# A graph convolution with its first third rebuilt: root, bias, column sums and low parts moved

**Profile.** One profiled execution on the slowest core, in us unless ns is written; L12 is line 12 of the kernel. 1 busy time (PEld: TensorE's weight loads), 2 busy tenths in 40 slices (PEclk: granted clock), 3 DMA queues, 4 the chain that ended last, 5 costly groups with the idle time before them and its releaser, 6 DMA issues.

```text
span 137.6 us, 3391 instructions
## 1 busy us (share of the span) xinstructions
PE 112.6 (82%) x1379; PEld 91.1 (66%) x1379; DVE 106.3 (77%) x198; ACT 62.5 (45%) x217; POOL 10.8 (8%) x33
## 2 busy tenths in 40 slices
PE   0325699428999999999999999999999999999400
PEld 0214378316898888888879888888888888667300
DVE  1979997778478799998999999999996438412491
ACT  4469935990553323657219046280553766100000
POOL 7438700000000000000000000000000000000000
PEclk9999999995599999999999999999999999999985
DMA  3998359970000000270000000000000000000087
GB/s 99 356 396 271 86 187 344 402 292 5 0 0 0 0 5 0 19 291 5 0 0 5 0 5 0 0 10 0 5 0 0 5 2 5 5 5 0 7 324 286
DMA packets 6066, 11.76 MB, mean 85 GB/s; under 512 B 392, under 2 KB 776, under 8 KB 6047
## 3 DMA queue, kind: packets, MB, share of 16 engines
q1 hardware_dynamic: 5854, 10.91, 22.7%
q0 software_dynamic: 192, 0.59, 1.3%
HBM read 9.40 MB, written 2.10 MB: 84 GB/s over the span
## 4 chain that ended last, share of the span: by engine, by line
PE 70%; DVE 15%; ACT 6%; DMA 3%; issue 2%; SPq 1%; DVEq 0%; ACTq 0%
PE ps_a L866 14%; PE ps_g L828 13%; PE ps_g L879 11%; PE ps_g L880 11%; PE ps_g L878 11%; DVE xn L625 3%; DMA xn<-in_x_dram 3%; PE ps_m L975 2%; DVE w_lo L361 2%; PE ps_g L876 2%; DVE stats L354 2%; PE ps_m L821 2%; DVE h0t_lo L368 1%; ACT sup_hi L703 1%; ACT h L640 1%
## 5 line engine op out<-in xcount | busy, mean ns | idle before, releaser
L440 DVE TENSOR_TENSOR oh_lo<-iota,pairs 128x3072 f16<-128x3072 f16 x16 | 28.0, 1751 | 2.3 <-PE ps_a L866 1.3
L681 ACT ACTIVATE c_junk<-ps_a 128x128 f16<-128x128 f32 x64 | 16.6, 291 | 27.2 <-DVE at_lo L497 27.2
L879 PE MATMUL ps_g<-sup_lo,at_hi 128*128 128x512 f32 x64 | 25.3, 396 | 0.0
L880 PE MATMUL ps_g<-sup_hi,at_lo 128*128 128x512 f32 x64 | 25.3, 396 | 0.0
L878 PE MATMUL ps_g<-sup_hi,at_hi 128*128 128x512 f32 x64 | 25.3, 396 | 0.0
L866 PEld LDWEIGHTS ps_a<-words,oh_lo 128*128 128x128 f16 x768 | 20.6, 96 | 2.1 <-issue 2.1
L866 PE MATMUL ps_a<-words,oh_lo 128*128 128x48 f16 (+1 forms) x768 | 21.4, 184 | 0.0
L485 DVE TENSOR_TENSOR words<-oh_se,w_de 128x1536 f16<-128x1536 f16 x16 | 15.2, 949 | 0.0
L681 ACT ACTIVATION_READ_ACCUMULATOR c_junk<-ps_a 128x1 f32 x64 | 14.3, 224 | 0.0
L828 PE MATMUL ps_g<-w_hi,h0t_lo 128*128 128x512 f32 x32 | 10.6, 460 | 4.1 <-DVE h0t_lo L368 4.1
L880 PEld LDWEIGHTS ps_g<-sup_hi,at_lo 128*128 128x128 f32 x64 | 12.0, 188 | 2.9
(11 more groups left out here) (152 smaller groups left out, 144.1 us busy)
## 6 DMA issues: line engine op xcount, KB each, us to landing
w_gW<-in_L_gnn_gW_dram SPq DMA_DIRECT2D x3, 1024.0 KB, 5.5
xn<-in_x_dram SPq DMA_DIRECT2D x4, 512.0 KB, 4.4
w_W<-in_L_gnn_W_dram SPq DMA_DIRECT2D x2, 1024.0 KB, 6.9
out_dram<-xn SPq DMA_DIRECT2D x8, 256.0 KB, 2.4
w_W<-in_L_gnn_gWs_dram SPq DMA_DIRECT2D x1, 1024.0 KB, 12.9
dst_flat<-in_dst_dram SPq DMA_DIRECT2D x1, 132.0 KB, 2.2
w_flat<-in_edge_weight_dram SPq DMA_DIRECT2D x1, 132.0 KB, 2.2
src_flat<-in_src_dram SPq DMA_DIRECT2D x1, 132.0 KB, 2.1
```

Source lines behind the costliest of these rows:

```text
L440: v.tensor_tensor(oh_lo[:, b].rearrange("p c (k two) -> p c k two", two=2), in_pairs(iota_16[:, :]).broadcast_to([P, HC, P // 2, 2]), cols ...
L681: a.activation(c_junk[:, s, :].rearrange("p (b d) -> p b d", b=2), ps_a[:, par].rearrange("p b (s d) -> p b s d", s=MT)[:, :, s], ACT.Copy ...
L879: mm(o, at_hi[:, par, s, :], sup_lo[:, s, :], start=False, stop=False)
L880: last = mm(o, at_lo[:, par, s, :], sup_hi[:, s, :], start=False, stop=s == MT - 1)
```

**Old kernel.**

| engine | busy us | share of the span | instructions |
|---|---|---|---|
| TensorE | 112.6 | 82% | 1379 |
| VectorE | 106.3 | 77% | 198 |
| ScalarE | 62.5 | 45% | 217 |
| GpSimd | 10.8 | 8% | 33 |

**Task.**

```python
h = jnp.maximum(_layernorm(x, axis=-1), 0.0)          # x: 1024 x 512
def gcn(h, W, b, act):
    support = h @ W                                    # 512 x 512
    msg = adj_vals[:, None] * support[src]             # first 16384 edges
    agg = jax.ops.segment_sum(msg, dst, num_segments=N)
    return act(agg + b)
h = gcn(feat, W0, b0, jax.nn.relu)
h = gcn(h, W1, b1, lambda x: x)
...
pooled = jax.ops.segment_sum(h, graph_ids, num_segments=G) / counts
g = jax.nn.sigmoid(pooled)[graph_ids]
z = jax.nn.relu(g @ gW1 + gb1)
z = jax.nn.relu(z @ gW2 + gb2)
z = jax.nn.relu(z @ gW3 + gb3)
return x + (z + (g @ gWs + gbs))
```

**Modification.** The inverse root is no longer applied in the normalisation (which now only subtracts the mean and takes the relu) but as the scale when a support tile leaves PSUM. The x tile 0 and W0, in two halves, are loaded ahead of the weights of the edges. The root of a mean-free row being positive, the relu commutes with it. The bias, scaled, is written into the aggregation's bank by ScalarE instead of two rows of products. The high parts of a block are written by eight activations that also return the column sums, where they were two activations and eight more for the sums; they carry the weight scale, which is undone after the aggregation. For the first two blocks (`SUB = 2`) TensorE subtracts the high part in the bank and ScalarE copies the rest out. The four low parts of W0 are all VectorE's (GpSimd had two), and the order of work on three engines is new.

```diff
-    TINY = 2.0 ** -100
+    TINY = 2.0 ** -60
+    SUB = 2
...
             sp.dma_start(dst_flat[:, :], ...
+            sp.dma_start(xn[:, 0:2, :], xv[:, 0:2, :]).then_inc(s_x[0], 16)
+            sp.dma_start(w_sb["W0"][:, 0:2, :], wv[:, 0:2, :]).then_inc(s_w0, 16)
+            sp.dma_start(w_sb["W0"][:, 2:4, :], wv[:, 2:4, :]).then_inc(s_w0b, 16)
             sp.dma_start(w_flat[:, :], ...
-            for m in range(0, MT, 2):
-                if m == MT // 2:
-                    sp.dma_start(w_sb["W0"][:, :, :], ...
-                if m == MT - 2:
-                    sp.wait_ge(s_std, 1)
+            for m in range(2, MT, 2):
                 sp.dma_start(xn[:, m:m + 2, :], ...
...
-            for f in range(FT // 2):
-                pool.wait_ge(s_w0hi, f + 1)
-                pool.tensor_tensor(w0_lo[:, f, :], ...
# VectorE
+            def sup_low(m):
+                dve.wait_ge(s_suphi, m + 1)
+                v.scalar_tensor_tensor(sup_lo[:, m, :], ps_g[:, m % 2, :], rstd[:, m:m + 1],
+                                       sup_hi[:, m, :].bitcast(F32), ALU.mult, ALU.subtract).then_inc(s_suplo, 1)
...
-                v.scalar_tensor_tensor(at_lo[:, par, :, d], ps_a[:, par, b, :]...,
-                                       w_unscale[:, :], at_hi..., ALU.mult, ALU.subtract).then_inc(s_atlo, 1)
+                v.tensor_tensor(at_lo[:, par, :, d], ps_a[:, par, b, :]...,
+                                at_hi..., ALU.subtract).then_inc(s_atlo, 1)
...
+            aggregates(0)
+            v.tensor_scalar(ntn[:, 0, 0:2], mv[:, 0:2, 1], EPS, None, ALU.add).then_inc(s_var, 1)
+            weight_tops()
+            statistics(2)
+            statistics(3)
+            means(2)
+            h0t_low(0)
+            for f in range(FT):
+                w0_low(f)
+            h0t_low(1)
+            inverse_root(0)
+            statistics(4)
+            statistics(5)
+            means(4)
+            sup_low(0)
+            h0t_low(2)
+            weight_scale()
+            edge_sources()
+            sup_low(1)
+            h0t_low(3)
+            edge_destinations()
+            edge_weights()
...
+            range_check()
+            inverse_root(1)
+            h0t_low(4)
+            sup_low(2)
...
                 onehot_lo(0, 0, False)
                 sup_low(3)
                 h0t_low(5)
+                onehot_lo(1, 1, False)
+                factors(0)
+                sup_low(4)
+                h0t_low(6)
+                weighted(0, 0)
+                h0t_low(7)
+                sup_low(5)
                 weighted(1, 1)
                 onehot_lo(2, 0, True)
+                sup_low(6)
                 weighted(2, 0)
                 onehot_lo(3, 1, True)
+                sup_low(7)
                 weighted(3, 1)
                 factors(1)
-                for i in range(3, NG):
+                for i in range(2, NG):
                     for b in range(2):
                         onehot_lo(2 * i + b, b, True)
                         weighted(2 * i + b, b)
-                    for b in range(2):
-                        at_low(2 * i - 2 + b, (i - 1) % 2, b)
+                    if i > SUB:
+                        for b in range(2):
+                            at_low(2 * i - 2 + b, (i - 1) % 2, b)
# ScalarE
-            a.activation(h0[:, m % 2, :], xn[:, m, :], ACT.Relu, bias=negm[:, m:m + 1],
-                         scale=rstd[:, m:m + 1]).then_inc(s_h0, 1)
+            a.activation(h0[:, m % 2, :], xn[:, m, :], ACT.Relu, bias=negm[:, m:m + 1]).then_inc(s_h0, 1)
...
-                a.activation(sup_hi[:, m, :], ps_g[:, m % 2, :], ACT.Copy).then_inc(s_suphi, 1)
+                act.wait_ge(s_rstd, 1 if m < NORM[1].start else 2)
+                a.activation(sup_hi[:, m, :], ps_g[:, m % 2, :], ACT.Copy, scale=rstd[:, m:m + 1]).then_inc(s_suphi, 1)
...
+            def at_high(i, par, reused=True):
+                act.wait_ge(s_built, 2 * i + 2)
+                if reused:
+                    act.wait_ge(s_agg, i - 1)
                 for s in range(MT):
-                    a.activation(c_junk[:, s, :]...,
+                    a.activation(at_hi[:, par, s, :]...,
                                  ps_a[:, par]...[:, :, s], ACT.Copy, accum_out=c_part[:, bass.ds(i, 1), s]).then_inc(s_c, 1)
+            def at_low(h, par, b):
+                act.wait_ge(s_taken, h + 1)
+                a.activation(at_lo[:, par, :, b * HD:(b + 1) * HD], ps_a[:, par, b, :]..., ACT.Copy).then_inc(s_atlo_act, 1)
+            def seed(i, par, first=False):
+                if first:
+                    act.wait_ge(s_suplo, MT - 1 + par)
+                else:
+                    act.wait_ge(s_h1, i - 1)
+                a.activation(ps_g[:, par, :], b0_sb[:, :], ACT.Copy, scale=w_scale[:, :]).then_inc(s_seed, 1)
# TensorE
+            def take_high(h):
+                b, par = h % 2, h // 2 % 2
+                pe.wait_ge(s_c, MT * (h // 2 + 1))
+                mm(ps_a[:, par, b, :]..., neg_r[:, :], at_hi[:, par, :, b * HD:(b + 1) * HD],
+                   start=False, stop=True, skip_group_check=True).then_inc(s_taken, 1)
...
-                mm(o, ones_r[:, :], b0_r[:, :], start=True, stop=False)
...
+            support_high(0)
+            support_high(1)
+            support_low(0)
+            support_last(0)
+            transpose_h0(2)
+            support_low(1)
+            support_last(1)
+            transpose_h0(3)
+            transpose_edges(S_LO)
+            transpose_edges(S_HI)
+            support(2)
+            transpose_h0(4)
+            for r in (D_LO, W_HI, W_LO):
                 transpose_edges(r)
             pe.wait_ge(s_range, 1)
...
+            support(3)
+            transpose_h0(5)
+            support(4)
+            transpose_h0(6)
+            support(5)
+            transpose_h0(7)
+            support_high(6)
+            support_low(6)
...
                 build(0)
+                support_last(6)
                 build(1)
                 support(7)
+                take_high(0)
+                take_high(1)
                 build(2)
...
                 build(3)
```

More of the change, by code:

```diff
@@ L203, in gnn_block @@
-        s_sums, s_var, s_std, s_rstd, s_h0, s_h0tp, s_h0thi, s_h0tlo = (sem(k) for k in (
-            "s_sums", "s_var", "s_std", "s_rstd", "s_h0", "s_h0tp", "s_h0thi", "s_h0tlo"))
+        s_onehot, s_wk, s_built, s_taken, s_atlo, s_atlo_act, s_c = (sem(k) for k in (
+            "s_onehot", "s_wk", "s_built", "s_taken", "s_atlo", "s_atlo_act", "s_c"))
+        s_sums, s_var, s_std, s_rstd, s_mean, s_h0, s_h0tp, s_h0thi, s_h0tlo = (sem(k) for k in (
+            "s_sums", "s_var", "s_std", "s_rstd", "s_mean", "s_h0", "s_h0tp", "s_h0thi", "s_h0tlo"))
@@ L325, in _, with aggregates @@
                                 blk2[:, a].unsqueeze(2).broadcast_to([P, NB, P // 2, 2]), op).then_inc(s_below, 1)
[L327 to L348, removed]
             def statistics(m):
-                for t in (m, m + 1):
-                    dve.wait_ge(s_x[m // 2], 16)
-                    mark(v.bn_stats(stats[:, t, :], xn[:, t, :]))
+                dve.wait_ge(s_x[m // 2], 16)
+                mark(v.bn_stats(stats[:, m, :], xn[:, m, :]))
+            def aggregates(m):
                 dve.wait_ge(s_v, chain[0])
@@ L357, in statistics, with means @@
                     mark(v.bn_aggr(mv[:, t, :], stats[:, t, :]))
+                dve.wait_ge(s_v, chain[0])
+            def means(m):
+                aggregates(m)
+                v.tensor_scalar(negm[:, m:m + 2], mv[:, m:m + 2, 0], -1.0, None, ALU.mult).then_inc(s_mean, 1)
             def w0_low(f):
@@ L388, in _ @@
[L388 to L407, removed]
@@ L425, in _ @@
[L425 to L433 removed]
+                v.tensor_tensor(rstd[:, t], rstd[:, t], ntn[:, 1, t], ALU.mult).then_inc(s_rstd, 1)
@@ new lines, in weight_tops, with weight_scale @@
+            def weight_tops():
+                dve.wait_ge(s_wf, 16)
+                link(v.tensor_reduce(w_top[:, 0:1], w_flat[:, :], AX_X, ALU.max, apply_absolute_value=True))
+                dve.wait_ge(s_ident, 5)
+                v.tensor_scalar(w_diag[:, :], ident[:, :], w_top[:, 0:1], None, ALU.mult).then_inc(s_diag, 1)
+            def weight_scale():
+                dve.wait_ge(s_wrep, 1)
+                link(v.tensor_reduce(w_top[:, 1:2], ps_a[:, 1, 1, 0:P], AX_X, ALU.max))
+                link(v.tensor_scalar(w_top[:, 2:3], w_top[:, 1:2], TINY, None, ALU.max))
+                link(v.tensor_scalar(w_top[:, 3:4].bitcast(I32), w_top[:, 2:3].bitcast(I32), 0x7F800000, None,
+                                     ALU.bitwise_and))
+                link(v.tensor_scalar(w_unscale[:, :], w_top[:, 3:4], 1.0 / TOP, None, ALU.mult))
+                v.reciprocal(w_scale[:, :], w_unscale[:, :]).then_inc(s_wrep, 1)
@@ new lines, in edge_sources, with edge_destinations @@
+            def edge_sources():
+                dve.wait_ge(s_gsd, 16)
```

(214 more changed lines are left out.)

194 lines of the change are left out of this document (47 added, 147 removed).

**Forecast.** TensorE, gapless from 31.52 to 119.51 us with an unchanged 18.1 us behind, was taken as the bound. An earlier start and fewer products summed to a 10 us gain, less 2.5 for hand-overs: 131.5 us, range 127.5 to 136.

**After the run.** The edit saved 5.7% of the run time.

The changed kernel takes 131.38 us (median of 4 runs, 129.84 to 131.76) where the kernel before took 139.19 us beside it: a ratio of 0.943, with a 95% interval of 0.938 to 0.948. The profiled execution took 131.1 us, its span is 129.2 us. The kernel's runs differ with TensorE's mean granted clock: 129.84 us at 0.980, 131.1 to 131.76 at 0.966 to 0.968. In the profiled one the granted clock was 0.66 on average from 20 to 25 us; where the others lost it, no trace shows.

What follows compares the result with a forecast made beforehand.

Steps and rivals of the forecast that it cites:

- First transpose near 8 us, first products 3 us earlier: First third: without root and weight scale ahead, first transpose near 8 us, not 11.73; W0 sent second starts products 3 us earlier.
- Four low parts of W0 on VectorE at the price of two: First third, VectorE: all four low parts, with GpSimd idle, at about the 2.87 us that two took.
- VectorE decides, fifth half at 50 us and aggregation from 48.5 us by a sum without idle time: One-hots and weighted words pass through VectorE: fifth half at 50 us, not 56.72; first aggregation product at 48.5, not 57.63.
- The 2.5 us taken off for hand-overs: Taken off the summed gain of 10 us, for hand-overs between three engines that no sum of durations holds.
- The step that was mis-sized: TensorE's gapless stretch: eight bias products of 0.33 us leave, 2.6 us in all; four subtracting products put back 1.3 us.
- The last low parts would not delay the last aggregation: Behind the column sums, they wait for ScalarE as before (3.31 us) and still end before the last aggregation.
- The way to slower, all 96 support products at 0.47 us: Support products at 0.47, not 0.23 us, take 45 us; aggregation starts near 60, time 141 us; slower given 0.06.

**Why the prediction was nearly right, and where it was off.**

The prediction said 131.5 us, 127.5 to 136; measured were 131.38 us, from 139.19.

**The main cause** is that TensorE reaches its first aggregation product at 50.28 us, not 57.63, because the support products begin earlier and then wait less. Of these 7.35 us, 3.15 are the start: the products begin at 10.71 us, not 13.86, as the first tile is normalised without its root and W0 is already there. The other 4.20 us are a shorter stretch between start and aggregation, 39.57 us and not 43.77: tile 2 was normalised from 24.44 us, behind a root that VectorE computed after the edge work, and now from 11.44.

For the start the runs show the cause. In every trace a delay of these products reached the end undiminished. With W0 put behind x tiles 2 to 5 they began 3.39 us later and aggregation ended 3.58 us later; with the root ahead of the normalisation again, 4.67 and 5.74, and the median was 135.89 us; with W0 back behind x tiles 2 and 3 as well, 5.23 and 6.29, and 136.61 us of the kernel before's 138.4. With W0 alone behind x tiles 2 and 3 the trace has 2.05 and 2.02, but the median, 131.39 us, shows nothing of it. So root and W0 together cost some 5 us when both are undone; but the start is then 2.1 us later than it was before, which leaves, as an estimate, some 3 us of the 7.8 for them.

The shorter stretch is shown in part only. With the root's wait back it grew by 1.06 us, to 40.63; 3.15 us stayed gone even with both undone. They come with the rest of the change, and the traces point to the new order of work: from the first one-hot to the first aggregation product it was 32.9 us before and is 20.5 us now, with root and W0 undone as without, and VectorE's idle time from its first one-hot to its fifth fell from 5.7 us to 0.07. A part may be the granted clock, which was 0.54 from 30 to 35 us and 0.77 from 35 to 40 before, and 0.66 from 20 to 25 us now: by an estimate from these rows 3.45 us of full speed were lost before and 1.7 now. No run tried the order alone or held the clock, so what each gave stays open.

**First transpose near 8 us, first products 3 us earlier**: they came at 7.81 us and 3.15 us earlier.

**Four low parts of W0 on VectorE at the price of two**: 2.48 us, where two took 2.87. Before, GpSimd computed the other two beside them, in 1.27 and 1.72 us, and VectorE's took 1.18 and 1.77 us. GpSimd's two in the kernel before (start us, us, engine, line):

```profile
12.88 2.96 POOL L293 TENSOR_TENSOR w_lo<-w_W,w_hi 128x512 fp32r<-128x512 f32 x2
```

Now each takes 0.68 us, while GpSimd issues its indirect transfers and makes an iota. The Trainium skill, "SBUF — State Buffer", section "Who interferes with whom", says that a VectorE instruction with two SBUF inputs contends with a GpSimd instruction that reads SBUF. The two traces agree: 1.18 and 1.77 us beside such an instruction, 0.68 us without.

**VectorE decides, fifth half at 50 us and aggregation from 48.5 us by a sum without idle time**: from 29.78 to 48.75 us the chain is VectorE's, which is busy for 21.08 of the 21.15 us up to its fifth half, and the two came at 50.93 and 50.28 us, 0.93 and 1.78 us late. From 10 to 29.78 us VectorE was busy for only 16.37 of 19.78 us: it waited 0.56 us for a high part of the support, 1.08 us for one of the transposed tile, and 1.04 us at the branch for the edge values. That is more than it came late, so some durations of the sum must have been too long; its terms aren't on record, and which ones stays open. The rest of the 1.78 us lies behind VectorE: its last words end at 48.75 us, and the build that needs them ends at 50.28. The 2.5 us taken off for hand-overs covered all this, but where they would fall was not said, and that their size fits is partly luck.

**The step that was mis-sized** is the aggregation stage: eight bias products at 0.33 us, 2.6 us in all, less 1.3 us for four subtracting ones. About 0.1 us of each bias product was the price of the first product after a build, which stays: the first product of an aggregation now takes 0.32 us, the others 0.23. With a stand-in for the bias product put back, the stage grew by 1.9 us, that is 8 x 0.23. A subtracting product takes 0.23 us too, and two of the four lie ahead of the stage (at 45.87 us). The first of the eight bias products was counted twice, as the lead of the stage was taken from behind it. The errors nearly cancel, which is luck: 1.3 us expected, 1.14 us measured from the first product behind the bias to the end, where seven bias products less two subtracting ones, at 0.23 us, are 1.15. The four low parts on TensorE are worth 0.5 us by the medians and 1.6 by the ratios of a run that gave them back to VectorE, which no term of the sum names; the difference between the two figures stays open.

**The last low parts would not delay the last aggregation**: they waited 4.59 us for ScalarE, not 3.31, and still were done about 2.1 us ahead.

**The way to slower, all 96 support products at 0.47 us**, came true in part only. The first eight took 3.75 us, 0.47 each, though the rows have a granted clock of 1.00 there. After a wait of 2.18 us for edge words, the clock fell to its 1.2 GHz level for about the first half of tile 2's products (granted 0.50 from 22 to 24 us): twelve took 4.35 us, where the next twelve, at the 2.4 GHz level, took 2.99. The Trainium skill, "TensorE: Matmul & The Clock Gate", section "Wait — 56ns, not 53.3ns?", has 427 ns and 216 ns for 512 columns at the two levels. The trace shows the two levels, at 0.47 and 0.23 us for these fp32r products, and the measurement decides. The time given for this way, 141 us, left out the 1.3 us that the forecast takes off in the aggregation stage; with them it is some 140.

**What to carry to other kernels.**

Look for a factor on the rows (a root, a scale) that commutes with what follows, and apply it where a later stage leaves PSUM anyway: the wait for it then lies beside the products and not ahead of them. In every trace here a lead at the head of a chain without slack was kept to the end. Where two things gate the same start, look at both: in the traces W0 early gave 2.0 us with the root out of the way and 0.55 us without, though the medians (0.0 and 0.7 us) don't show this. A product removed saves its steady time and not the time shown at its place, if it pays for opening a stage that the next one will then open.

**What the runs showed of the hardware.**

- The same kernel ran at different mean granted clocks from one run to the next: 129.84 us at 0.980 and 131.1 to 131.76 us at 0.966 to 0.968. A wait alone doesn't tell whether the clock falls: 2.18 us without a product were followed by four products in 2.06 us (granted 0.50 from 22 to 24 us), and in the run with the low parts back on VectorE 2.29 us were followed by four in 1.17 us (granted 1.00). An effect of 1 to 2 us can be hidden by such differences, as with W0 behind x tiles 2 and 3.
- A granted clock of 1.00 in the rows doesn't tell the pace of the first products: eight took 3.75 us from 10.71 us, 0.47 each, where the rows have 1.00 from 10 to 15 us, and four took 1.08 us from 15.34 us.
- ScalarE's high parts with column sums cost no more than the sums alone: 64 activations of 128 columns into fp32r take 293 ns each, where those into an fp16 tile that nobody read took 291 ns.
